# Attention: which engine subtracts for the low halves of the softmax weights in the slots that carry row maxima

## The edit

In the slots 6 <= r < 26 of pairs 0 to 4, `pools` is now true for every slot. Before, the slots with r divisible by 4 (8, 12, 16, 20 and 24) were VectorE's. The other slots keep their engine: r % 3 == 2 is Pool's, and in the last pair every second slot is.

```diff
         def pools(n):
 
             i, r = divmod(n, SLOTS)
             if i == PAIRS - 1:
                 return n % 2 == 1
-            return r % 4 != 0 if QK_JOBS <= r < QK_JOBS + MAX_SLOTS else r % 3 == 2
+            return QK_JOBS <= r < QK_JOBS + MAX_SLOTS or r % 3 == 2
```

## The program it belongs to

```python
def _attention(x, Wqkv, Wproj):
    B, T, D = x.shape
    qkv = (x @ Wqkv).reshape(B, T, 3, H, HD)
    q, k, v = (qkv[:, :, 0], qkv[:, :, 1], qkv[:, :, 2])
    scores = jnp.einsum('bqhd,bkhd->bhqk', q, k) * jnp.float32(HD) ** (-0.5)
    attn = jax.nn.softmax(scores, axis=-1)
    out = jnp.einsum('bhqk,bkhd->bqhd', attn, v).reshape(B, T, D)
    return out @ Wproj
```

## Where the time went without the edit

| | |
|---|---|
| median of 3 runs | 2050.55 us (2047.8 to 2053.05) |
| the profiled execution's own time | 2051.94 us |
| its span | 2050.2 us |
| TensorE matmul busy | 1720.0 us (84%) |
| VectorE busy | 1317.2 us (64%) |
| ScalarE busy | 1080.7 us (53%) |
| Pool busy | 656.9 us (32%) |
| Pool's subtractions L2021 | 220 instructions, 217.8 us |
| VectorE's subtractions L1938 | 70 instructions, 73.4 us |
| VectorE's reductions L2133 | 360 instructions, 194.3 us |

### One profiled run, no edit

How to read it: one execution, slowest core, us unless ns; L and a number is a source line. 1 busy time by engine, 2 the same in 40 slices (tenths; PEclk the granted TensorE clock), 3 DMA queues, 4 the chain that set the end, 5 groups by cost and what they waited for, 6 DMA issues and landing times. The chain is left out here.

```text
span 2050.2 us, 32020 instructions
## 1 busy us (share of the span) xinstructions
PE 1720.0 (84%) x11666; PEld 966.2 (47%) x11667; DVE 1317.2 (64%) x2430; ACT 1080.7 (53%) x1887; POOL 656.9 (32%) x744
## 2 busy tenths in 40 slices
PE   4889795999997899688638999999999979439995
PEld 2444343555554466455315545454545435325663
DVE  8778778777774321596347667777776757636424
ACT  4775436877773200364313666666675873236431
POOL 7887103533341000051200433333333441330004
PEclk9999996999999899899879999999999999769998
DMA  4011100011112611031250000000000002488537
GB/s 163 1 42 42 26 14 24 18 34 35 34 34 67 216 47 37 19 103 39 106 192 16 24 9 17 9 17 9 9 1 1 1 26 77 161 300 309 192 117 272
DMA packets 88538, 146.66 MB, mean 72 GB/s; under 512 B 14866, under 2 KB 57106, under 8 KB 88384
## 3 DMA queue, kind: packets, MB, share of 16 engines
q1 hardware_dynamic: 82400, 118.21, 17.2%
q0 software_dynamic: 5984, 26.39, 3.8%
HBM read 91.13 MB, written 53.44 MB: 71 GB/s over the span
## 5 line engine op out<-in xcount | busy, mean ns | idle before, releaser
L2021 POOL TENSOR_TENSOR a_p_lo<-a_work,a_p_hi 128x416 f16<-128x416 f32 (+3 forms) x220 | 217.8, 1015 | 432.3 <-ACT a_p_hi L2087 432.3
L2133 DVE TENSOR_REDUCE a_maxima<-bank 128x1 f32<-128x418 f32 (+3 forms) x360 | 194.3, 580 | 15.4 <-PE bank L2226 10.5
L2078 ACT ACTIVATE a_work<-bank 128x416 f32<-128x416 f32 (+2 forms) x360 | 165.8, 513 | 40.0 <-PE bank L2248 39.0
L1203 POOL TENSOR_TENSOR x<-g_work,g_p_hi 128x416 f16<-128x416 f32 (+1 forms) x120 | 122.3, 1041 | 166.5 <-ACT g_p_hi L1197 165.7
L2087 ACT ACTIVATE a_p_hi<-a_work 128x832 f16<-128x832 f32 (+2 forms) x180 | 161.6, 898 | 5.2
L75 PE MATMUL bank<-g_p_hi,h_hi 128*128 128x416 f16 (+1 forms) x480 | 163.4, 340 | 0.0
L77 PE MATMUL bank<-g_p_hi,h_lo 128*128 128x416 f16 (+1 forms) x480 | 162.9, 339 | 0.0
L76 PE MATMUL bank<-x,h_hi 128*128 128x416 f16 (+1 forms) x480 | 162.8, 339 | 0.0
L258 POOL TENSOR_SCALAR h_hi<-e_iota,e_table 125x128 f16<-125x128 f16 x240 | 154.6, 666 | 12.9 <-PE bank L468 12.9
L2226 PE MATMUL bank<-a_k,a_q 128*128 128x418 f16 (+3 forms) x360 | 110.4, 351 | 54.8 <-DVE a_k L2121 33.8
L2247 PE MATMUL bank<-a_q,a_k 128*128 128x416 f16 (+2 forms) x360 | 123.9, 344 | 7.7 <-DVE a_q L2137 7.7
(11 more groups left out here) (375 smaller groups left out, 4760.8 us busy)
## 6 DMA issues: line engine op xcount, KB each, us to landing
x_w<-in_L_ffn_W SPq DMA_DIRECT2D x48, 384.0 KB, 5.3
slot_rows<-a_stack SPq DMA_DIRECT2D x2, 5184.0 KB, 22.8
x_row<-slot_rows SPq DMA_DIRECT2D x27, 384.0 KB, 3.8
slot_out<-x_y SPq DMA_DIRECT2D x27, 384.0 KB, 4.7
qkv_w<-in_L_ffn_Wqkv SPq DMA_DIRECT2D x18, 384.0 KB, 3.5
p_w<-in_L_gnn_W SPq DMA_DIRECT2D x4, 1536.0 KB, 6.8
w<-in_L_gnn_W SPq DMA_DIRECT2D x16, 384.0 KB, 5.7
p_x_hi<-hidden_hi POOLq DMA_DIRECT2D x4, 1024.0 KB, 8.4
```

Of the source, the lines that this page charges most:

```text
L1203: ins = pool.tensor_tensor(self.lo[:, u % 2, k + i, 0:w], work[:, i, :], self.hi[:, u % 2, k + i, 0:w], ALU.subtract)
L2021: ins = pool.tensor_tensor(p_lo[0:r, n % RING, hd, 0:w], work[0:r, n % RING, hd, 0:w], p_hi[0:r, n % RING, hd, 0:w], ALU.subtract)
L2078: ins = act.activation(work[0:r, n % RING, hd, 0:w], s.ps[2 * (n % 2) + hd][0:r, 0:w], ACT.Exp, scale=scale)
L2133: ins = dve.tensor_reduce(maxima[0:rows(t), hd * NT + t, g:g + 1], bank[0:rows(t), 0:w], AX.X, ALU.max)
```

## Timing with the edit

Change in run time: -0.6%.

The changed kernel took 2038.17 us (median of 5 runs, 2036.15 to 2043.09), the kernel before 2050.55 us (median of 5 runs, 2047.8 to 2053.05). The ratio is 0.994, with a 95% interval of 0.9925 to 0.9955: 12.4 us less between the medians, and clear of noise. The profiled execution took 2036.15 us, its span is 2034.0 us.

The account below looks back on a forecast made before the run. VectorE was taken to bound the row-maximum slots, with room on Pool. Gains of 11.6 us (15 late slots) and 2.5 us (10 early slots), 14.1 us together, less about 1.6 us held back, gave 2038 us, range 2031 to 2047.

Parts of the forecast that it names:

- What bounded the slots: Maxima slots (r = 6 to 25) of pairs 0 to 4: VectorE bounds them; TensorE's loads waited 67.5 us for its reductions.
- The late slots: r = 16, 20 and 24 of pairs 0 to 4: about 0.77 us gained in each of 15 slots, 11.6 us.
- What the next wait would take: About 1.6 us held back from the 14.1 us, for gains that the next wait takes.
- The early slots: r = 8 and 12 beside the value jobs: 0.25 us gained in each of 10 slots, 2.5 us.
- Pool's room: Moved slots: Pool should keep up, 1.90 us of work against steps of 2.56 us or more.
- The way to a slower kernel: Pool falls behind after a value job, low halves late for TensorE: 0.4 us lost per moved slot, 2060 us; slower 0.04.

Follow-up runs that it names:

- the kernel whose stand-in was stretched: Changed kernel, but VectorE also subtracts two constant arrays of the same shapes and types in each of the 25 moved slots; 2070.09 us, ratio 1.0083.

## Review

### Why the prediction was right

The time was 2038.17 us, where 2038 us was forecast. In this part r is the number of a slot in its pair of heads (0 to 29), and the step from r is the time from the start of slot r's exponentials to those of the next slot. "The slots" are the time from the first exponentials to the last: 570.34 us before and 556.88 us after.

**What bounded the slots.** The prediction said that VectorE sets the pace of the slots with row maxima, since only two banks hold the products and TensorE waits for each reduction. This is shown. A kernel in which Pool makes all the low halves, as after the change, but VectorE spends 1.01 us in each of the 25 moved slots on a reduction that nobody waits for, took 2053.58 us against 2053.66 us before, ratio 1.0002 (0.999 to 1.0013). So the main cause of the gain is the time that VectorE no longer spends, 25 subtractions of 1.02 us (0.93 us from the start of one to the start of what follows), and not where or when the low halves are made.

**The late slots.** The prediction took one difference, 3.33 us for a step with the subtraction less 2.56 us for the step behind it, as 0.77 us for each of 15 slots (r = 16, 20 and 24), 11.6 us. They gave 10.7 us in the traces, and a kernel that moves only these three per pair was 10.9 us shorter in its slots. The sum was near, the even share was not: r = 16 gave 0.93 us, r = 24 gave 0.78 us, and r = 20, the one that was read, gave 0.51 us in four pairs and 0.13 us in the fifth. The step behind it was not the right thing to compare with, since it belongs to a slot with other work: with the subtraction gone and Pool idle, the step that was read took 2.40 us and not 2.56 us. That is 0.94 us less, and the change gave only 0.51 us of it, for the reason told under "What the next wait would take".

What decides is the other work of VectorE around the slot. r = 16 and 24 have reciprocals of 0.8 us beside the three reductions of 1.6 us, and the step without the subtraction is 2.34 to 2.49 us; little or nothing of the 0.93 us was hidden there. Before r = 20 VectorE rounds the weights of the pair after next (0.95 us) in four pairs, and in the fifth pair it does not. There is 0.8 us of slack in that place, for one instruction: the step took 2.34 us with neither, 2.40 and 2.47 us with one of the two, and 3.34 us with both.

**The early slots.** It forecast 0.25 us for each of the ten slots r = 8 and 12, since the jobs for the values beside them leave VectorE waiting for ScalarE. They gave 0.15 and 0.39 us, 2.7 us in all against 2.5 us. The sum is near, and part of the subtraction is hidden there, as it said; but no row stood behind the 0.25 us, and neither slot gave it.

**What the next wait would take.** It held back 1.6 us of the 14.1 us for that, without naming a cause. What was given back was 1.7 us, and it was not a wait for data but an instruction made longer: the rounding of the weights takes 1.37 us in place of 0.95 us in four pairs, because Pool now subtracts beside it. With Pool's subtraction left out in the moved slots alone, the instruction was back at 0.95 us and the slots were 1.7 us shorter, in that one step; they took 15.1 us less than before. So the 1.6 us was near by luck. So is the closeness of the whole: 12.5 us were forecast, the slots gave 13.5 us, and the medians differ by 12.4 us, with runs that spread over 5 to 7 us.

**Pool's room.** It forecast that Pool keeps up, with 1.90 us of work in steps of 2.56 us or more. The conclusion held: TensorE's weight loads waited 3.7 us for Pool's low halves after the change and 3.9 us before. The premise did not. The step from r = 10 took 1.75 us and that from r = 12 2.21 us in four of the pairs, before and after; they stand between steps of 4.6 to 6.2 us, in which Pool has time to spare. The way to a slower kernel that was named, Pool falling behind after such a job, did not show.

### What to carry to other kernels

To price an instruction that is moved off a pacing engine, look at the step of every place from which it goes, not of one, and compare it with the same step where the instruction is missing, not with the step behind it. Slack in a place pays for one instruction only, so the same 0.93 us was worth 0.13 us in one place and 0.93 us in another. Then look at what the receiving engine will now run beside: here an instruction of VectorE that reads two arrays from SBUF was made longer by Pool's subtractions (0.95 to 1.37 us), and that took 1.7 us of 15.1 us. Whether another order of the two would save it was not tried. And a stand-in for a removed cost must be measured itself before its run is read; one of the same shape took up to 1.79 us where 1.02 us was meant.

### What the runs showed of the hardware

VectorE and Pool held each other up only in some of VectorE's instructions. A subtraction of 832 columns from two arrays in SBUF took 1.02 us with Pool idle, and beside Pool's subtractions a median of 1.61 us in 25 places; the rounding of 768 columns from two arrays went from 0.95 to 1.37 us. Which engine loses differs: in five of the 25 places VectorE kept its 1.01 to 1.02 us, and one instruction of Pool took 2.13 us in place of 0.97 us. A reduction over 832 columns of one array in SBUF took 1.01 us in every one of 25 places beside Pool, and the reductions of the banks took 0.58 us each before and after the change. Where VectorE lost, Pool lost as well: four instructions took 5.26 us in one such place and 3.77 us alone.

The Trainium skill, page "SBUF — State Buffer", section "Who interferes with whom", has the rule: "A DVE instruction with two SBUF inputs contends with a GpSimd instruction that reads SBUF", and one with at most one SBUF input, outside certain faster modes, does not. The traces agree on both sides: with two inputs VectorE's 1.02 us became a median of 1.61 us or, in five places, Pool's 0.97 us became 2.13 us; with one input, a reduction, it was 1.01 us throughout.

TensorE's clock fell after a single gap, but not each time. In the kernel whose stand-in was stretched, TensorE was idle for 2.14 us at the same point of four pairs of heads. In one of them it had been busy for 1.36 us in a stretch of 3.50 us, and over the next 4 us the mean granted clock was 0.57, for 3 us of them 0.50, the level of 1.2 GHz. In three of the four pairs the clock fell so, and the step there took 3.79 to 3.97 us; in the other the granted clock stayed at 1.00, and the step took 2.56 us, though the 4 us up to the end of the gap look alike in all four (TensorE busy for 1.91 to 1.93 us). In the changed kernel the longest wait of TensorE for a reduction is 1.1 us, and the granted clock of the slots is 1.00.
